# Loading each slab tile with eight DMAs of 16 partitions, from a layout in which the 16 runs of a DMA are adjacent

**Trace summary.** One profiled execution on the slowest core, in us unless ns is written; L12 is line 12 of the kernel. 1 busy time (PEld: TensorE's weight loads), 2 busy tenths in 40 slices (PEclk: granted clock), 3 DMA queues, 4 the chain that ended last, 5 costly groups with the idle time before them and its releaser, 6 DMA issues.

```text
span 336.1 us, 3352 instructions; the slowest of 8 cores (334.5 to 336.1 us)
## 1 busy us (share of the span) xinstructions
PE 270.8 (81%) x1431; PEld 126.1 (38%) x1431; DVE 74.5 (22%) x149; ACT 43.1 (13%) x99; POOL 2.5 (1%) x15
## 2 busy tenths in 40 slices
PE   0579899988999767589876966997866999998980
PEld 0436444443533222153222315442222445455660
DVE  4631776617024000000600000061000006000012
ACT  1204211101500000060000004200000421000020
POOL 2000000000000000000000000000000000000000
PEclk9999999997999997999998997999799999999985
DMA  7999999999999999999999999999999999999800
GB/s 161 324 346 331 330 331 353 343 335 346 329 341 343 349 329 344 344 344 348 334 341 336 351 331 344 346 344 336 326 346 336 345 342 341 331 338 342 293 5 25
DMA packets 9811, 106.74 MB, mean 318 GB/s; under 512 B 1088, under 2 KB 2368, under 8 KB 4544
## 3 DMA queue, kind: packets, MB, share of 16 engines
q1 hardware_dynamic: 9792, 106.49, 93.8%
HBM read 106.32 MB, written 0.16 MB: 317 GB/s over the span
## 4 chain that ended last, share of the span: by engine, by line
DMA 48%; PE 42%; DVE 4%; ACT 3%; issue 1%; SPq 1%; DVEq 0%; ACTq 0%
DMA own_ring<-slab 45%; PE ps L1921 29%; PE ps L1908 5%; PE ps L1898 3%; DMA own_x<-x_turned 3%; ACT own_turned L1726 2%; DVE own_emb L1813 1%; DVE own_h L1811 1%; PE ps L2001 1%; PE ps L1949 1%; PE ps L1935 1%; SPq L1684 0%; PE ps L1889 0%; PE ps L1961 0%; ACT own_wide L1734 0%
## 5 line engine op out<-in xcount | busy, mean ns | idle before, releaser
L1921 PE MATMUL ps<-own_ring,own_emb 128*64 128x512 f32 (+1 forms) x880 | 194.6, 579 | 32.6 <-DMA own_ring<-slab 27.0
L1921 PEld LDWEIGHTS ps<-own_ring,own_emb 128*64 128x64 f32 x880 | 65.8, 141 | 140.2 <-issue 90.7
L1908 PE MATMUL ps<-own_ident,own_ring 128*128 128x128 f32 x200 | 32.4, 308 | 22.4 <-DMA own_ring<-slab 16.6
L1781 DVE COPY own_edge<-ps 128x512 f32<-128x512 f32 (+2 forms) x7 | 3.8, 540 | 199.5 <-PE ps L1935 172.6
L1908 PEld LDWEIGHTS ps<-own_ident,own_ring 128*128 128x128 f32 x200 | 23.8, 154 | 34.5 <-issue 13.2
L1726 ACT ACTIVATE own_turned<-ps 128x512 f32<-128x512 f32 (+1 forms) x55 | 28.4, 557 | 27.8 <-PE ps L1908 27.5
L1734 ACT ACTIVATE own_wide<-ps 128x512 f32<-128x512 f32 (+1 forms) x7 | 3.8, 537 | 202.9 <-PE ps L1921 202.9
L1833 DVE TENSOR_REDUCE own_greatest<-own_turned 128x1 f32<-128x5120 f32 x5 | 27.4, 5479 | 5.4 <-ACT own_turned L1726 5.4
L1949 PE MATMUL ps<-own_turned,own_edge 128*64 128x320 f32 x152 | 26.5, 434 | 0.0
L1949 PEld LDWEIGHTS ps<-own_turned,own_edge 128*64 128x64 f32 x152 | 12.8, 137 | 12.6 <-issue 8.4
L1898 PEld LDWEIGHTS ps<-own_small,own_h_t 64*128 64x128 f32 x80 | 10.5, 205 | 6.8 <-issue 6.8
(11 more groups left out here) (52 smaller groups left out, 48.9 us busy)
## 6 DMA issues: line engine op xcount, KB each, us to landing
own_ring<-slab SPq DMA_DIRECT2D x31, 2560.0 KB, 31.4
own_ring<-slab SPq DMA_DIRECT2D x8, 1280.0 KB, 31.3
own_ring<-slab SPq DMA_DIRECT2D x15, 640.0 KB, 26.5
own_ring<-slab SPq DMA_DIRECT2D x1, 1536.0 KB, 12.7
own_x<-x_turned SPq DMA_DIRECT2D x8, 160.0 KB, 21.8
own_ring<-slab SPq DMA_DIRECT2D x1, 1024.0 KB, 8.5
own_ring<-slab SPq DMA_DIRECT2D x1, 384.0 KB, 23.5
own_ring<-slab SPq DMA_DIRECT2D x1, 256.0 KB, 19.7
```

Of the source, the lines that this page charges most:

```text
L1908: done = nc.tensor.transpose(k.bank(TURN_BANKS[n % 2], P, m * P), tile(u)[:, at, c:c + P], o.ident[:])
L1921: done = nc.tensor.matmul(k.bank(PANEL_BANK[panel], cols, rows=slice(D * half, D * half + D)), o.emb[:, b, :], tile(u)[:, at, q * cols:(q ...
```

**Old kernel.**

- median of 3 runs: 339.99 us
- profiled execution, its own time: 337.94 us
- span of the slowest core: 336.1 us
- PE busy: 270.8 us (81%)
- PE waits for slab tiles, in the chain of waits: 27.0 us (L1921), 16.6 us (L1908)
- SyncE waits for TensorE to release a slot: 265.3 us
- queue q1: 9792 packets, 106.49 MB, 93.8% of 16 engines
- packets under 512 B: 1088

**Reference program.**

```python
# x is (5120, 64), adj is (5120, 5120), float32; norm() is a layer norm without weights
h = maximum(norm(x), 0)
e = concat([u(h[:2048]), i(h[2048:])])       # par0 * par1 * (diag * h) @ W + h
t = adj @ (adj.T @ e)                        # the two large products
x = x + norm(t) * ln_gamma + ln_beta + h
# the second layer prunes edges by their softmax scores; where no edge survives it adds 0
h = maximum(norm(x), 0)
x = x + hypergraph_layers(h, adj)
```

**Patch.** The 128 partitions of a tile are numbered p = 8e + k, with e from 0 to 15 and k from 0 to 7. Before, one DMA loads all 128 of them. After, DMA number k loads the 16 partitions k, k+8, ..., k+120. The host writes each panel in the order (k, e, block, column), so that the 16 runs of one DMA are adjacent in memory. Each DMA adds 16 to the tile's semaphore, so the count awaited is 128 in place of 16 for a load. The same numbers reach the same places; the work of all engines except SyncE is unchanged.

```diff
+ENGINES = 16
...
-        counts[slot, nth] = counts.get((slot, nth), 0) + 16
+        counts[slot, nth] = counts.get((slot, nth), 0) + 16 * (P // ENGINES)
...
-        self.slab_v = [[i[f"slab{c}"][OWN * at:OWN * (at + cols)].rearrange("(p b n) -> p b n", p=P, b=OB)
+        self.slab_v = [[i[f"slab{c}"][OWN * at:OWN * (at + cols)].rearrange("(k e b n) -> k e b n", e=ENGINES, k=P // ENGINES, b=OB)
...
-        sp.dma_start(tile(u), o.slab_v[slab][panel][:, b:b + n, :]).then_inc(loaded[nth][slot], 16)
+        for j in range(P // ENGINES):
+            sp.dma_start(tile(u)[j::P // ENGINES], o.slab_v[slab][panel][j, :, b:b + n, :]).then_inc(loaded[nth][slot], 16)
...
-    panels = [slab[:, at:at + cols].reshape(OB, P, cols) for at, cols in zip(PANEL_AT, PANELS)]
-    return np.concatenate([np.swapaxes(panel, 0, 1).reshape(-1) for panel in panels])
+    panels = [slab[:, at:at + cols].reshape(OB, ENGINES, P // ENGINES, cols) for at, cols in zip(PANEL_AT, PANELS)]
+    return np.concatenate([panel.transpose(2, 1, 0, 3).reshape(-1) for panel in panels])
```

**After the run.** New time over old: 1.533, so slower.

The kernel with the change takes 521.03 us, the median of 10 runs (517.29 to 523.95), against 339.74 us before (337.78 to 341.69, 10 runs). The ratio is 1.533, with a 95% interval of 1.527 to 1.539: slower by 181 us. The profiled execution took 522.4 us, and its slowest core has a span of 520.6 us.

A forecast was written before the change was run, and what follows sets the result against it. The prediction took the kernel to be bound by its slab loads from 20 to 315 us. A better read rate saves 5.5 us and more loads cost nothing: 340.0 - 5.5 = 334.5 us, range 325 to 344 us.

The forecast's parts named there:

- the kernel is bound by its loads: From 20 us to 315 us loads set the pace at 337 to 343 GB/s; time comes off almost only by a higher rate.
- The 90.5 us: TensorE's idle time for slabs in the kernel before, taken as showing that TensorE has room to follow.
- the bytes and the 8 rows that each engine handles per tile stay: In the slab loads, each DMA engine's bytes and rows per tile were claimed unchanged; only read addresses and load count change.
- neighbouring runs would be read at 346 GB/s: Slab loads: 16 adjacent runs spread reads better over memory, 346 against 340 GB/s, 1.8% more, 5.5 us off 314 us.
- The slices of 351 and 353 GB/s: Best slices of the page before, against a usual 340 GB/s; the basis for estimating 346 GB/s.
- 464 loads in place of 58 cost nothing: Slab loads: 406 more completion writes on each engine, priced at nothing because smaller transfers had not lowered the rate before.
- 0.33 us per issue: SyncE's cost to issue each load, taken from the profile before and applied to the new loads.
- the 2.6 us of the forecast: SyncE's issue time per tile; for a 640 KB tile against 1.9 us to move, some 15 tiles losing 10 us in all.
- the forecast had 7.5: Time in us to move a full tile, set against 2.6 us for SyncE to issue it.
- issued a median of 30.2 us before they land: SyncE's lead over the transfers in the kernel before, so the queue was claimed not to run dry.
- The way to the other side that was named: Completion writes hold engines, 10 us, without better rate 350 us; chance of slower by over 1% was 0.18.
- The 25 ns: Assumed time each completion write holds its DMA engine until the row before has landed; 406 of them make 10 us.

**Why the prediction was wrong.**

The forecast was 334.5 us, and the kernel took 521.0 us. The main cause: a tile loaded by eight DMAs one after the other, each into 16 partitions that lie eight apart, arrives at only some 215 GB/s, while one DMA into all 128 partitions moved 337 to 343 GB/s. It is the choice of the partitions that one DMA fills that costs, not the number of DMAs. The kernel was bound by the arrival of its tiles before, so the whole loss of rate became time: 105 MB take about 309 us at 340 GB/s and 488 us at 215, an estimate of 179 us more where 181 were measured. What shows it is a pair of kernels that load each tile with two DMAs of 64 partitions: with the lower and the upper half of the partitions the kernel took 507.8 us at 208 to 216 GB/s, with the even and the odd partitions 342.8 us at 324 to 333 GB/s, beside 343.1 us for the kernel before.

The Trainium skill has a rule for it (SBUF — State Buffer, Door 1: The DMA port swizzle): the partitions are reached through 16 ports, and bits 2 to 4 and bit 6 of the partition's number choose the port; it lists 0 to 63 on 8 ports, with about 218 GB/s at most. The two halves agree on full tiles, at 208 to 216 GB/s. By the same bits, partitions eight apart lie on 8 ports, two of them on each, and the kernel with the change moved 201 to 227 GB/s in slices 2 to 31. Even partitions lie on all 16, and that kernel ran at the old rate. For 16 partitions in a row the page has 4 ports and about 109 GB/s; here a kernel whose eight DMAs per tile go to 16 consecutive partitions each moved 124 to 133 GB/s on its slowest core. There the measurement is above the page's figure, which is for one such transfer; in the queue the next DMA goes to different ports. On smaller tiles the measurements are above it too: up to 259 GB/s in a slice of the kernel with the change and up to 249 with the two halves, where the page has about 218. So its figure is no ceiling for a queue of such DMAs. The rule also gives the engines of the undivided load their places (DMA: Bandwidth & Descriptors, The descriptor swizzle: each engine of a 128-partition transfer writes one port); no trace here shows which engine wrote which partition.

Point by point:

- That the kernel is bound by its loads, so that a change of the rate goes through to the end, was right, only in the other direction. TensorE's matmuls waited 169.0 us for slab tiles, in place of 43.6 us. The 90.5 us that the forecast named as TensorE's idle time is a sum over matmuls and weight loads that run side by side; the matmuls were idle for only 65.3 us of the span before in all.
- That "the bytes and the 8 rows that each engine handles per tile stay" was taken to mean that the engines' side stays as it is. This is the step that failed. It counted the rows and didn't ask which of them are written at the same time. The bytes and rows did stay, but a 20 KB row took 1.52 us on average in place of 0.96 us. Before, a DMA had all 128 partitions as destinations; after, it has 16 that lie eight apart. When only the order of the eight DMAs was altered (0, 4, 1, 5, 2, 6, 3, 7), the time fell from 521.0 us to between 457.6 and 471.4 us with the same work, and its fastest core reached 355 GB/s. That engines meet at the same destinations at the same time is the explanation that fits all of these runs; the trace doesn't show it directly.
- That neighbouring runs would be read at 346 GB/s, for a gain of 5.5 us, did not come true: with the changed kernel's DMAs reading from the old addresses it took 523.8 us, with neighbouring runs 521.0 us. Both of these were held back by their destinations, so a gain at 340 GB/s isn't excluded, but no run here shows one. The slices of 351 and 353 GB/s that were taken as a sign of room are the top of a spread from 324 to 353.
- That 464 loads in place of 58 cost nothing was wrong too, but it is the smaller part. The forecast took 0.33 us per issue from loads of 128 partitions. The issues of the new loads take a median of 0.574 us, and one came every 0.64 us over the last 80, so a 640 KB tile takes 5.1 us to issue and not the 2.6 us of the forecast. (A full tile takes 7.7 us at 340 GB/s, where the forecast had 7.5; that changes nothing.) Most of these carry 80 KB, so the issues alone hold the rate to 128 GB/s, and the DMA engines were busy 47% of the time from 460 to 500 us. The forecast counted on loads being issued a median of 30.2 us before they land; the 80 KB loads landed 4.7 us after their issue. A rough size is the difference between the kernel with 464 loads eight apart and the one with two halves: 13 us of the 181 us. That is a net figure: the first was a little ahead on the later full tiles (219 to 227 GB/s against 207 to 218) and lost more than that at its end. With 464 loads over all 128 partitions the kernel took 393.1 us, 48 us above the kernel before, but its rows were also eight times shorter, so that isn't the price of the number alone.
- The way to the other side that was named, each completion write holding its engine for 25 ns, to 350 us, had the direction by another mechanism. With two completion writes per tile and engine and the lower and upper halves as destinations the rate was already down to 208 to 216 GB/s, so the writes aren't what lowers it. The 25 ns was taken from no row. In the trace's records of single packets the short ones took 9 ns on average before and 16 ns after (the longest before took 25 ns), 6.8 us more per engine in all; what they may delay behind them stays open.

TensorE's longer busy time (338.6 us against 270.8) is a consequence: its granted clock on the profiled core fell from a mean of 0.959 to 0.802, as it idled for tiles, and its 512-column matmuls averaged 763 ns in place of 623. It isn't the cause, since its matmuls waited 169.0 us for data all the same.

**What to carry to other kernels.**

When a load that runs at the limit is cut up by partitions, look at which partitions each piece fills, not only at bytes and rows per engine: pieces that take every second partition kept the full rate, pieces that take a contiguous half or every eighth partition ran at about 215 GB/s in place of 340. If a load must be cut so, the order of the pieces in the queue is worth a trial. A busy share of the DMA engines near 1 says nothing on whether they are fast: compare the GB/s. And check small pieces against the issue: 80 KB per 0.64 us is 128 GB/s, whatever the engines could do.

**What the runs showed of the hardware that was not expected.**

- The order of DMAs in one queue matters: altering it alone moved the same bytes to the same places at 231 to 271 GB/s on the slowest core where it was 205 to 222, and at up to 355 GB/s on the fastest. The cores of that run had spans from 403.1 to 455.8 us.
- How long a load holds SyncE depends on its shape (medians): 0.328 us for 128 whole rows, 0.574 us for 16 partitions eight apart, 0.418 us for 16 in a row, 0.582 and 0.597 us for 64 (the two kernels with two DMAs per tile), and 0.639 us for 128 partitions with an eighth of each row. What in the issue takes the time wasn't tried; the kernel with even and odd partitions ran at the full rate with its 0.597 us all the same.
- The address pattern, runs 20 KB or 160 KB apart in full tiles, made no difference at some 215 GB/s (521.0 against 523.8 us).
